# A two-layer graph network with a slice-attention block: node degrees by a product, an early weight fold, and a last chunk finished in two halves

## The chip, the cores and the metric

The kernel runs on one core of a Trainium2 chip. Its engines are TensorE (PE, matrix products; PEld is its weight load), VectorE (DVE), ScalarE (ACT), GpSimd (POOL) and SyncE (SP, which here only issues transfers). The metric is the device time of one run in microseconds (us); lower is better.

## The reference, cut to what matters

There are 3125 nodes with 256 channels and 53125 directed edges sorted by destination, self loops included.

```python
def _sage_conv(x, src, dst, W_proj, b_proj, W_l, b_l, W_r):
    xp = jax.nn.relu(x @ W_proj + b_proj)
    msg_sum = jax.ops.segment_sum(xp[src], dst, num_segments=n)
    cnt = jax.ops.segment_sum(jnp.ones_like(dst, dtype=x.dtype), dst, num_segments=n)
    aggr = msg_sum / jnp.maximum(cnt, 1.0)[:, None]
    out = aggr @ W_l + b_l + x @ W_r
    norm = jnp.linalg.norm(out, axis=-1, keepdims=True)
    return out / jnp.maximum(norm, EPS)
...
h = jax.nn.relu(_sage_conv(layernorm(x), src, dst, ...layer 1...))
x = x + _sage_conv(h, src, dst, ...layer 2...)
...
# slice attention on layernorm(x): the slice weights need
x_mid = (x @ W_x + b_x) per head
slice_weights = softmax((x_mid @ W_slice + b_slice) / clip(temperature, 0.1, 5.0))
...
```

The in-degree `cnt` of every node divides the sums of both layers. `W_x`, `W_slice` and the temperature can be multiplied together before any node is seen: the kernel calls that product the fold.

## The kernel before

The nodes stand in 25 tiles of 125 (`T`, `TN`); a chunk is four tiles (`CT`), so there are six chunks (`CH`) and one tile, `LAST` = 24, left over; `EARLIER` = 20 is the first tile of the last full chunk. Each engine runs a program of its own that is written out by hand; semaphores tie them together, and each engine takes its instructions strictly in the order of that program.

**The front.** For each tile a step `front(n)` is written in every engine's program. DVE normalizes rows (`norm_x`, `row_stats_x`), splits them into a high half (ACT, `rows_high`) and a low half (`row_lows`, on DVE or, for the tiles of `LOWS_BY_POOL`, on POOL), SP transposes the halves by DMA (`turn`, into `hT`), PE multiplies (`project`: lines 926 and 932; `times_wl`: line 941), ACT evicts (`projected`, `high`), DVE makes the low half of the message rows (`low`, line 1620) and adds the bias (`add_bias`, line 1624), and ACT's queue stores that (`store_xr`). PE's `front(n)` holds `times_wl` of tile n-2 and `project` of tile n-1.

Between these steps DVE finds each partition's edge window: POOL gathers a row of destinations (line 652), a coarse window (line 657), and ten fine windows (lines 663 and 664), and DVE waits for each of them (`row_in`, `coarse_in`, `win_in`). DVE then counts the edges of each node (`cnt`, partition p holding nodes 25p to 25p+24) and builds, with PE and ACT, the count matrix `adj` from one-hot rows (`one_hots`, `count`, `store_counts`). From tile 19 (`EARLY`) on, twelve groups of that stand inside the front.

**The fold.** PE multiplies `wxT` by `wsl` (line 975) and `bxT` by `wsl` (line 977) after `front(4)`, and spreads the temperature over the partitions by a product (line 981). DVE scales the results after its own `front(5)` (lines 1731 to 1738).

**The degrees.** The sums need the degrees in node order, tile by tile. POOL stores `cnt` to memory and reads it back, four bytes at a time, in the other order:

```python
pool.dma_start(cnt_dram.rearrange("(p c) -> p c", c=T), cnt).then_inc(cnt_out, 16)
...
pool.dma_start(rcnt[0:TN, :], cnt_dram.rearrange("(t p) -> p t", p=TN), allow_slow_non_contiguous=True).then_inc(cnt_in, 16)
```

**Layer 1.** PE sums each tile's messages (`sum_tile`: 25 products of line 1021). DVE scales by the degrees and adds (`combine`, line 1849, after a load of the stored rows by SP), ACT squares (line 1399) and takes the root (line 1404), and when all four tiles of a chunk have that, DVE scales them (`finish`, lines 1861 to 1874). In the sums of the next chunk PE then runs layer 2's `project` and `times_wl` of those four tiles, at the ninth and the seventeenth product of a sum. The tail is what is left after the last chunk: tiles 19 to 24. Layer 2's sums start with `first_sums_2` at 358.72 us, once all but one of those are done. Layer 2, the slice attention and the output follow; the change doesn't touch them.

Of the kernel before, what the change touches and what calls it, by code (L numbers as in the profile page):

```python
# [40 lines left out]
def bass_gnn_ffn_kernel(nc, x, src, dst, Wp1, bp1, Wl1, bl1, Wr1, Wp2, bp2, Wl2, bl2, Wr2,  # L41
# [83 lines left out]
    with ExitStack() as ctx:  # L125
# [324 lines left out]
        def _(sp):  # L450
# [31 lines left out]
            sp.dma_start(temp, temperature.rearrange("a h b c -> a (h b c)")).then_inc(fold_in, 16)  # L482
            sp.dma_start(wxT, W_xT).then_inc(fold_in, 16)
            sp.dma_start(wsl, W_slice).then_inc(fold_in, 16)
            sp.dma_start(bxT, b_xT).then_inc(fold_in, 16)
            sp.dma_start(bsl, b_slice.rearrange("(a g) -> a g", a=1)).then_inc(fold_in, 16)
# [430 lines left out]
        def _(pe):  # L917
# [139 lines left out]
            def layer_1(general):  # L1057
# [1103 lines left out]
```

## Time and profile before

| | us |
|---|---|
| median of 3 runs | 637.07 |
| range of the 3 runs | 635.64 to 637.29 |
| the profiled execution's own time | 636.04 |
| its span, first to last instruction | 634.5 |
| PE busy | 572.9 |
| DVE busy | 385.3 |
| ACT busy | 285.1 |
| POOL busy | 178.3 |

The span is that of the profiled execution; its own time is 1.5 us longer than the span. Busy time is not time on the path: an engine's idle time matters only where it is the one the others wait for.

### The profile page before, as it was taken

The numbers are of one execution on the slowest core, as the hardware profiler recorded it, in microseconds if no ns is written. First come the engines' busy times: TensorE is split into PE (matmuls) and PEld (weight loads), VectorE is DVE, ScalarE is ACT, GpSimd is POOL, SyncE is SP. The second block draws the span as 40 slices with busy tenths as digits, with TensorE's granted clock in tenths as the row PEclk, the third lists the DMA queues.
The fourth block names the chain that finished last, engine by engine and source line by source line (L and its number), as shares of the span: only waits on it lengthen the run. The fifth ranks groups of instructions, "written<-read, shape, count | busy, mean of one in ns | idle before, by whom it ended". The sixth has DMA issues, their size and how long they took to land. (4 is left out here: it accounts for less than half of the span.)

```text
span 634.5 us, 13567 instructions
## 1 busy us (share of the span) xinstructions
PE 572.9 (90%) x4006; PEld 419.5 (66%) x4006; DVE 385.3 (61%) x1055; ACT 285.1 (45%) x640; POOL 178.3 (28%) x241
## 2 busy tenths in 40 slices
PE   0787786899999999999997999999999999799898
PEld 0566665666676777767675665666666666577797
DVE  3757885778658676865733105323557889796432
ACT  2324465677667766666652201101134455663200
POOL 4262440001122112312313201101313466686000
PEclk9988897999999999999998899999999999899999
DMA  6654658320222122122225912133333345376165
GB/s 142 130 102 106 155 128 76 85 66 2 50 67 59 42 65 65 32 65 66 51 53 125 244 51 65 47 82 97 111 99 106 75 101 115 83 158 125 45 191 163
DMA packets 96901, 58.54 MB, mean 92 GB/s; under 512 B 63098, under 2 KB 93181, under 8 KB 96785
## 3 DMA queue, kind: packets, MB, share of 16 engines
q1 hardware_dynamic: 83837, 39.66, 28.4%
q0 software_dynamic: 5312, 11.83, 7.8%
q10 hardware_dynamic: 7700, 6.41, 3.7%
q8 instruction: 27, 0.44, 0.3%
q14 instruction: 25, 0.20, 0.1%
HBM read 27.64 MB, written 17.06 MB: 70 GB/s over the span
## 5 line engine op out<-in xcount | busy, mean ns | idle before, releaser
L1021 PE MATMUL ps<-y,adj 125*125 125x512 f16 x1250 | 300.9, 379 | 2.7 <-ACT adj L1362 1.7
L1021 PEld LDWEIGHTS ps<-y,adj 125*125 125x125 f16 (+1 forms) x1250 | 159.0, 136 | 76.5 <-ACT adj L1362 1.8
L1362 ACT ACTIVATE adj<-ps 128x500 f16<-128x500 f32 (+1 forms) x156 | 117.2, 756 | 46.4 <-PE ps L959 42.0
L1849 DVE SCALAR_TENSOR_TENSOR work<-ps,rcnt,work 125x256 f32<-125x256 f32 x100 | 48.1, 483 | 111.8 <-DMA work<-xr_scratch 63.2
L671 POOL TENSOR_TENSOR work<-work 125x256 f16<-125x256 f32 x37 | 32.5, 880 | 207.5 <-ACT work L1313 207.4
L1677 DVE TENSOR_TENSOR work<-work,low_t 128x512 f16<-128x512 f16 x157 | 68.8, 438 | 16.7 <-PE ps L959 14.8
L941 PE MATMUL ps<-wl,work 128*125 128x256 f32 x200 | 60.0, 426 | 19.8 <-ACT work L1320 10.9
L1399 ACT ACTIVATE ps<-work 125x256 f32<-125x256 f32 x50 | 19.7, 394 | 113.0 <-DVE work L1849 113.0
L959 PEld LDWEIGHTS ps<-work 128*128 128x128 f16 x628 | 49.1, 99 | 31.8 <-DVE work L1678 4.8
L1678 DVE TENSOR_TENSOR work<-work,key_t 128x500 f16<-128x500 f16 x157 | 64.8, 413 | 0.0
L959 PE MATMUL ps<-work 128*128 128x125 f16 x628 | 62.8, 222 | 1.1 <-DVE work L1678 0.7
L926 PE MATMUL ps<-work,wp 128*128 128x125 f16 x600 | 45.9, 232 | 17.3 <-DMA work<-work 14.2
L926 PEld LDWEIGHTS ps<-work,wp 128*128 128x128 f16 x600 | 40.5, 105 | 28.6 <-DMA work<-work 12.3
L941 PEld LDWEIGHTS ps<-wl,work 128*125 128x125 f32 x200 | 38.0, 205 | 31.1 <-ACT work L1320 19.6
L932 PE MATMUL ps<-wr,work 128*125 128x256 f16 x300 | 44.7, 289 | 0.0
L1106 PE MATMUL ps<-adj 128*125 128x512 f16 x150 | 38.3, 392 | 5.8 <-ACT adj L1494 5.8
L873 POOL TENSOR_TENSOR adj<-adj 125x512 f32<-125x512 f32 x24 | 26.3, 1096 | 41.2 <-DVE adj L2013 41.2
L1320 ACT ACTIVATE work<-ps,bias_p 128x125 f32<-128x125 f32 x100 | 30.5, 357 | 10.9 <-PE ps L926 10.7
L932 PEld LDWEIGHTS ps<-wr,work 128*125 128x125 f16 x300 | 34.7, 148 | 0.0
L1288 PE MATMUL ps<-y,adj 128*125 128x256 f16 x300 | 33.0, 273 | 1.1 <-DVE y L2113 1.1
L1288 PEld LDWEIGHTS ps<-y,adj 128*125 (+1 forms) x300 | 32.7, 137 | 1.5 <-DVE y L2113 1.5
L1624 DVE SCALAR_TENSOR_TENSOR work<-ps,bias_l 125x256 f32<-125x256 f32 x50 | 20.7, 415 | 19.4 <-PE ps L932 14.9
(217 smaller groups left out, 677.4 us busy)
## 6 DMA issues: line engine op xcount, KB each, us to landing
work<-in_x SPq DMA_DIRECT2D x50, 112.0 KB
work<-xr_scratch SPq DMA_DIRECT2D x50, 112.0 KB
adj<-x_scratch SPq DMA_DIRECT2D x50, 112.0 KB
xr_scratch<-work POOLq DMA_DIRECT2D x25, 125.0 KB, 2.6
x_scratch<-work POOLq DMA_DIRECT2D x25, 125.0 KB, 2.2
xr_scratch<-work ACTq DMA_DIRECT2D x25, 112.0 KB
out<-adj ACTq DMA_DIRECT2D x25, 112.0 KB
y_scratch<-work POOLq DMA_DIRECT2D x20, 125.0 KB, 2.5
```

What stands on the lines that cost most here:

```text
L671: pool.tensor_tensor(halves[0:TN, par, C:2 * C], src, halves[0:TN, par, 0:C], ALU.subtract).then_inc(lows_ready, 1)
L926: last = pe.matmul(ps[:, 5, mc * TN:(mc + 1) * TN], wp[:, b, kc, mc * P:(mc + 1) * P], hT[:, par, a * KC + kc, 0:TN], start=(a, b, kc) == ...
L932: last = pe.matmul(ps[0:TN, 7, 0:C], hT[:, par, a * KC + kc, 0:TN], wr[:, b, kc, :], start=(a, b, kc) == steps[0], stop=(a, b, kc) == step ...
L941: last = pe.matmul(ps[0:TN, 6, 0:C], xpT[:, par, kc, :], wl[:, kc, :], start=(kc == 0), stop=(kc == 1))
L959: last = pe.matmul(ps[:, bank, a * KEYS:(a + 1) * KEYS], oh_low[:, slot * 2 + a // 2, :, a % 2], oh_key[:, slot * 2 + a // 2, :, a % 2], s ...
L1021: last = pe.matmul(ps[0:TN, j % AGG_BANKS[k], :], adj[0:TN, t, bass.ds(TN * n, TN)], y[0:TN, t, :], start=(t == 0), stop=(t == LAST))
L1106: pe.matmul(to, f_xT[t % 2][:, a, kc, :], wxs[b][:, kc, :], start=(kc + a + b == 0), stop=False)
L1288: last = pe.matmul(ps[0:TN, j, 0:C], turned_weights(t, TN)[:, a * PAIRS + k, :], t_half[:, b, k, :], start=(a, b, k) == terms[0], stop=(a, ...
L1362: act.activation(adj[:, :, bass.ds(g * SUB * D5, SUB * D5)].rearrange("p s (q d) -> p q s d", q=SUB), ps[:, BANK[q % GC], 0:SUB * KEYS].re ...
L1677: dve.tensor_tensor(oh_low[:, pairs], iota_low.unsqueeze(1).to_broadcast(to[0]), one[0], ALU.is_equal)
L1678: dve.tensor_tensor(oh_key[:, pairs], iota_key.unsqueeze(1).to_broadcast(to[1]), one[1], ALU.is_equal).then_inc(oh_ready, 1)
L1849: last = dve.scalar_tensor_tensor(out=o, in0=ps[0:TN, j % AGG_BANKS[k], half * C:(half + 1) * C], scalar=rcnt[0:TN, bass.ds(n, 1)], in1=o, ...
```

## The change

It has three parts. The degrees go into node order by a product on PE: DVE spreads `cnt` into `cnt_q`, a 125 by 125 matrix, PE multiplies it by a constant 0/1 matrix `of_tile`, and DVE reads the result from PSUM; the store to memory and the gather are gone, and POOL now also does the low halves of tiles 20 and 21. The fold's loads are issued before those of `Wl1` and the biases, its products stand first on PE, and DVE's scaling stands after `front(0)`; the temperature is spread over 8 columns, not 512. In the last full chunk of layer 1, tiles 20 and 21 are rooted and scaled while tile 23 is summed (`part_norms`, `part_rows`), tiles 22 and 23 later; PE's steps for tiles 19 and 20 stand inside the sum of tile 24 (`LAST_STEPS`: after which product, which step).

```diff
+    LAST_STEPS = {3: (0, -1), 8: (1, -1), 14: (0, 0), 20: (1, 0)}
-    LOWS_BY_POOL = [n for n in range(T) if n >= 11 and n not in (20, 21)]
+    LOWS_BY_POOL = [n for n in range(T) if n >= 11]
...
 @block.sync
             load_weights(w_raw[:, 1], Wr1, w_raw_in[0])
+            sp.dma_start(temp, temperature.rearrange("a h b c -> a (h b c)")).then_inc(fold_in, 16)
+            sp.dma_start(wxT, W_xT).then_inc(fold_in, 16)
+            sp.dma_start(wsl, W_slice).then_inc(fold_in, 16)
+            sp.dma_start(bxT, b_xT).then_inc(fold_in, 16)
+            sp.dma_start(bsl, b_slice.rearrange("(a g) -> a g", a=1)).then_inc(fold_in, 16)
             load_weights(wl[:, :, :], Wl1, weights_in)
...
             turn(1, EARLIER + 1, 1)
+            turn(1, EARLIER + 2, 0)
...
             sp.wait_ge(agg_done[0], T)
...
-                for n in ((EARLIER + 2, EARLIER + 3), (LAST,), ())[piece]:
+                for n in ((EARLIER + 3,), (LAST,), ())[piece]:
...
 @block.gpsimd
-            pool.wait_ge(edge_steps, BY_EDGES["cnt_rows"])
-            pool.dma_start(cnt_dram.rearrange("(p c) -> p c", c=T), cnt).then_inc(cnt_out, 16)
-            front_lows(17, 18, 19)
-            pool.wait_ge(cnt_out, 16)
-            pool.dma_start(rcnt[0:TN, :], cnt_dram.rearrange("(t p) -> p t", p=TN), allow_slow_non_contiguous=True).then_inc(cnt_in, 16)
-            front_lows(*range(20, T))
+            front_lows(*range(15, T))
...
 @block.tensor
-            pe.wait_ge(weights_in, 16 * 3)
-            pe.wait_ge(w_lows, 2)
-            for n in range(1, 5):
-                front(n, n % 2, (n - 1) // 2)
-
             pe.wait_ge(fold_in, 16 * 5)
...
             pe.wait_ge(rt_row, 1)
-            pe.wait_ge(edge_steps, BY_EDGES["r0"])
-            pe.matmul(ps[:, 3, :], ones[0:1, :], rtemp_row.rearrange("a h g -> a (h g)"), start=True, stop=True).then_inc(rt_done, 1)
-            front(5, 1, 2)
+            pe.matmul(ps[:, 3, H:2 * H], ones[0:1, :], rtemp, start=True, stop=True).then_inc(rt_done, 1)
+            pe.wait_ge(weights_in, 16 * 3)
+            pe.wait_ge(w_lows, 2)
+            for n in range(1, 6):
+                front(n, n % 2, (n - 1) // 2)
...
-            pe.matmul(ps[0:1, 3, 0:1], cnt_row, ones[0:TN, 0:1], start=True, stop=True).then_inc(total_done, 1)
+            pe.matmul(ps[0:1, 3, 0:1], cnt_row, ones[0:TN, 0:1], start=True, stop=True)
+            pe.matmul(ps[0:TN, 3, T:2 * T], cnt_q.rearrange("p q c -> p (q c)"), of_tile, start=True, stop=True).then_inc(total_done, 1)
...
-                sum_tile(0, CH, 0, general, lambda t: next_steps(CH, 0, t))
-                project(1, EARLIER, 0, EARLIER // 2)
-                for n in range(EARLIER + 1, LAST):
-                    project(1, n, n % 2, n // 2)
-                    times_wl(1, n - 1, (n - 1) % 2)
-                times_wl(1, LAST - 1, (LAST - 1) % 2)
+                def last_steps(t):
+                    if t in LAST_STEPS:
+                        after, n = LAST_STEPS[t][0], EARLIER + LAST_STEPS[t][1]
+                        if after:
+                            times_wl(1, n, n % 2)
+                        else:
+                            project(1, n, n % 2, n // 2)
+
+                sum_tile(0, CH, 0, general, last_steps)
+                project(1, EARLIER + 1, 1, EARLIER // 2)
+                times_wl(1, EARLIER + 1, 1)
+                project(1, EARLIER + 2, 0, EARLIER // 2 + 1)
+                project(1, EARLIER + 3, 1, EARLIER // 2 + 1)
+                times_wl(1, EARLIER + 2, 0)
+                times_wl(1, EARLIER + 3, 1)
...
 @block.scalar
+            def part_norms(j0, j1):
+                act.wait_ge(sq_done[0], EARLIER + j1)
+                act.activation(nrm[:, j0:j1], ss[:, j0:j1], ACT.Sqrt).then_inc(nrm_ready[0], 1)
...
+                        if is_chunk(ch, CH - 1) and (j, t) == (2, 20):
+                            part_norms(0, 2)
+                        if is_chunk(ch, CH - 1) and (j, t) == (3, 20):
+                            late_rows(EARLIER)
...
 @block.vector
             weight_lows(0, [(w[:, 0], w[:, 1]) for w in (wp, wr)])
             dve.wait_ge(consts, 5)
+            dve.tensor_scalar(from5, past5, 0.0, None, ALU.is_ge)
+            dve.wait_ge(fold_in, 16 * 5)
+            c.link(dve.tensor_scalar(rtemp, temp, 0.1, 5.0, ALU.max, ALU.min))
+            c.link(dve.scalar_tensor_tensor(out=of_tile, in0=past5, scalar=float(D5), in1=from5, op0=ALU.is_lt, op1=ALU.mult))
+            dve.reciprocal(rtemp, rtemp).then_inc(rt_row, 1)
+            c.link(dve.tensor_tensor(from5, past5, of_tile, ALU.mult))
+            c.link(dve.tensor_reduce(in_tile, from5, AX_X, ALU.add))
+            dve.tensor_scalar(of_q, q_of, in_tile, None, ALU.is_equal)
             dve.wait_ge(row_in, 16)
...
             front(0, 0, 2)
+            dve.wait_ge(fold_done, 1)
+            dve.wait_ge(rt_done, 1)
+            dve.tensor_copy(rtemp_all, ps[:, 3, H:2 * H]).then_inc(rt_ready, 1)
...
+            last.then_inc(fold_ready, 1)
...
             dve.wait_ge(weights_in, 16 * 3)
             front(1, 1, 2)
...
-            dve.tensor_reduce(cnt_row, cnt, AX_X, ALU.add).then_inc(edge_steps, 1)
+            dve.tensor_reduce(cnt_row, cnt, AX_X, ALU.add)
+            dve.tensor_tensor(cnt_q, of_q, cnt.unsqueeze(1).to_broadcast([TN, D5, T]), ALU.mult).then_inc(edge_steps, 1)
...
             dve.wait_ge(total_done, 1)
+            c.link(dve.tensor_scalar(rcnt[0:TN, :], ps[0:TN, 3, T:2 * T], 1.0, None, ALU.max))
+            dve.reciprocal(rcnt[0:TN, :], rcnt[0:TN, :]).then_inc(rcnt_ready, 1)
             dve.tensor_scalar(covered[0:1, 0:1], ps[0:1, 3, 0:1], float(E), None, ALU.is_equal).then_inc(edge_steps, 1)
...
+            def part_rows(j0, j1):
+                dve.wait_ge(nrm_ready[0], CH if j0 == 0 else CH + 1)
+                c.link(dve.tensor_scalar(nrm[:, j0:j1], nrm[:, j0:j1], EPS_NORM, 1 / UNIT, ALU.max, ALU.mult))
+                c.link(dve.reciprocal(inv[:, j0:j1], nrm[:, j0:j1]))
+                for j in range(j0, j1):
+                    dve.tensor_scalar(o_t[:, j, :], o_t[:, j, :], inv[:, j:j + 1], 0.0, ALU.mult, ALU.max).then_inc(h_ready, 1)
```

PE's program at its beginning, before: the last two fronts ahead of the fold (lines 926, 932 and 941), the fold (lines 975, 977 and 981), and the step behind it.

```order
L941 MATMUL ps<-wl,work 125x256 x2
L926 MATMUL ps<-work,wp 128x125 x12
L932 MATMUL ps<-wr,work 125x256 x6
L975 MATMUL ps<-adj 128x64 x16
L977 MATMUL ps<-adj 1x64 x8
L981 MATMUL ps<-adj 128x512
L941 MATMUL ps<-wl,work 125x256 x2
```

And now, from PE's first product on; the same lines are numbered 930, 936 and 945 in the front, and 974, 976 and 979 in the fold.

```order
L970 MATMUL ps<-adj 125x1
L974 MATMUL ps<-adj 128x64 x16
L976 MATMUL ps<-adj 1x64 x8
L979 MATMUL ps<-adj 128x8
L930 MATMUL ps<-work,wp 128x125 x12
L936 MATMUL ps<-wr,work 125x256 x6
```

The fold has moved from behind four tiles' projections to ahead of the first. On DVE, before, its scaling stands behind `front(5)`:

```order
L1643 TENSOR_TENSOR work<-work 125x256
L1624 SCALAR_TENSOR_TENSOR work<-ps,bias_l 125x256
L1731 COPY adj<-ps 128x512
L1734 TENSOR_TENSOR adj<-ps,adj 128x512 x2
L1736 TENSOR_TENSOR adj<-ps,adj 1x512
L1738 TENSOR_TENSOR adj<-adj 1x512
```

And now on DVE, between the last instruction of `front(0)` (line 1660) and the first two of `front(1)`:

```order
L1660 TENSOR_TENSOR work<-work 125x256
L1731 COPY adj<-ps 128x8
L1734 TENSOR_TENSOR adj<-ps,adj 128x512 x2
L1737 TENSOR_TENSOR adj<-ps,adj 1x512
L1739 TENSOR_TENSOR adj<-adj 1x512
L1630 RECIPROCAL work<-work 125x1
L1633 TENSOR_SCALAR work<-work 125x256
```

It now stands ahead of the normalization of tile 2. The third place is PE's tail of layer 1; before, from the last products of tile 23 with the first ten of tile 24 (x17) on:

```order
L1021 MATMUL ps<-y,adj 125x512 x17
L926 MATMUL ps<-work,wp 128x125 x12
L932 MATMUL ps<-wr,work 125x256 x6
L1021 MATMUL ps<-y,adj 125x512 x8
L941 MATMUL ps<-wl,work 125x256 x2
L1021 MATMUL ps<-y,adj 125x512 x7
L926 MATMUL ps<-work,wp 128x125 x12
L932 MATMUL ps<-wr,work 125x256 x6
L926 MATMUL ps<-work,wp 128x125 x12
L932 MATMUL ps<-wr,work 125x256 x6
L941 MATMUL ps<-wl,work 125x256 x2
```

And now, from the same product on (line 1023 is the sum's):

```order
L1023 MATMUL ps<-y,adj 125x512 x11
L930 MATMUL ps<-work,wp 128x125 x12
L936 MATMUL ps<-wr,work 125x256 x6
L1023 MATMUL ps<-y,adj 125x512 x5
L945 MATMUL ps<-wl,work 125x256 x2
L1023 MATMUL ps<-y,adj 125x512 x6
L930 MATMUL ps<-work,wp 128x125 x12
L936 MATMUL ps<-wr,work 125x256 x6
L1023 MATMUL ps<-y,adj 125x512 x6
L945 MATMUL ps<-wl,work 125x256 x2
L1023 MATMUL ps<-y,adj 125x512 x4
```

Tile 19's projection stands six products earlier, and tile 20's steps stand inside the sum instead of behind it.

## Rows read from the trace of the kernel before

**Rows 1.** Stretches of the span: busy us of each engine, granted clock, DMA share, GB/s

```profile
130.00:140.00 10.00, 9.93 (x73) 6.57 (x72) 7.37 (x22) 6.99 (x12) 0.00 (x0) 1.00 0.15 49
sum 140.00, PE 100.35 PEld 80.23 DVE 97.16 ACT 65.18 POOL 41.96; mean PE 7.17 PEld 5.73 DVE 6.94 ACT 4.66 POOL 3.00
```

**Rows 2.** Instructions in order of time, 4 to 23 us: start, us, idle before, releaser

```profile
4.05 0.46 SPq L469 DMA_DIRECT2D wl<-in_Wl  x1
...
12.38 0.57 SPq L483 DMA_DIRECT2D adj<-in_W_xT  x1
...
14.56 0.38 DVE L1698 CAST adj<-adj 125x425 f32<-125x425 int32 x1 [2.73 <-DMA adj<-in_dst,adj]
...
15.23 1.42 PE L926 MATMUL ps<-work,wp 128*128 128x125 f16 x12 [6.83 <-DMA work<-work]
...
22.06 0.43 DVE L1708 CAST adj<-adj 125x512 f32<-125x512 int32 x1 [1.82 <-DMA adj<-in_dst,adj]
```

**Rows 3.** Instructions in order of time around the fold, 32 to 59 us

```profile
32.86 3.78 PE L975 MATMUL ps<-adj 64*128 64x64 f32 x32
...
41.45 0.42 DVE L1620 TENSOR_TENSOR y<-ps,y 125x256 f16<-125x256 f32 x1 [5.04 <-ACT y L1330]
...
42.96 1.21 POOL L664 DMA_INDIRECT adj<-in_src,adj  x1 [0.30 <-issue]
43.12 0.68 DVE L1731 COPY adj<-ps 128x512 f32<-128x512 f32 x1
...
46.36 0.14 DVE L1613 RECIPROCAL work<-work 125x1 f32<-125x1 f32 x1
...
58.49 0.48 DVE L1746 TENSOR_SCALAR adj<-adj 125x640 int32<-125x640 int32 x1
```

**Rows 4.** Transfers by line: count, KB each, median us from issue to landing

```profile
wl<-in_Wl SPq DMA_DIRECT2D x1, 256.0 KB, 4.2
...
work<-work SPq DMA_TRANSPOSE x50, 3.1
...
adj<-in_dst,adj POOLq DMA_INDIRECT x7, 5.4
...
rcnt<-cnt_scratch POOLq DMA_DIRECT2D x1, 12.2 KB, 15.8
```

**Rows 5.** Instructions in order of time, 90 to 121 us

```profile
90.67 3.83 POOL L702 DMA_DIRECT2D rcnt<-cnt_scratch  x1
...
91.68 1.13 PE L941 MATMUL ps<-wl,work 128*125 128x256 f32 x4 [1.12 <-DVE covered L1767]
...
111.26 1.11 PE L941 MATMUL ps<-wl,work 128*125 128x256 f32 x4
...
114.14 0.65 DVE L1776 TENSOR_SCALAR rcnt<-rcnt 125x25 f32<-125x25 f32 x1
...
120.06 1.08 PE L941 MATMUL ps<-wl,work 128*125 128x256 f32 x4
```

**Rows 6.** Two stretches of 2 us, columns as in the first group

```profile
14.00:16.00 2.00, 0.77 (x8) 0.80 (x9) 1.33 (x5) 0.00 (x0) 0.00 (x0) 1.00 1.15 252
...
100.00:102.00 2.00, 1.10 (x4) 0.64 (x4) 0.25 (x1) 1.16 (x3) 0.00 (x0) 1.00 1.05 47
```

**Rows 7.** Instructions in order of time, the tail of layer 1, 331 to 366 us

```profile
331.94 3.83 PE L1021 MATMUL ps<-y,adj 125*125 125x512 f16 x17
...
336.04 0.83 PE L926 MATMUL ps<-work,wp 128*128 128x125 f16 x12 [0.26 <-DMA work<-work]
...
343.06 0.83 PE L926 MATMUL ps<-work,wp 128*128 128x125 f16 x12 [1.42 <-DMA work<-work]
...
347.48 1.42 PE L926 MATMUL ps<-work,wp 128*128 128x125 f16 x12 [2.92 <-ACT work L1320]
...
357.79 1.10 PE L941 MATMUL ps<-wl,work 128*125 128x256 f32 x4 [1.08 <-DVE y L1620]
...
358.72 7.07 PE L1021 MATMUL ps<-y,adj 125*125 125x512 f16 x32
```

More of the change, by code:

```diff
@@ L245, in bass_gnn_ffn_kernel @@
         rtemp = r.take([1, H])
-        rtemp_row = r.take([1, H, G])
-        rtemp_all = r.take([P, HG])
+        rtemp_all = r.take([P, H])
+        past5 = r.take([TN, T])
+        from5 = r.take([TN, T])
+        of_tile = r.take([TN, T])
+        in_tile = r.take([TN, 1])
+        q_of = r.take([TN, D5, T])
+        of_q = r.take([TN, D5, T])
+        cnt_q = r.take([TN, D5, T])
         wxs_o = r.take([P, KC, HG])
@@ L438, in bass_gnn_ffn_kernel, with is_chunk @@
         PIECES = (0, 8), (8, 16), (16, EARLIER)
+        def is_chunk(ch, which):
+            return isinstance(ch, int) and ch == which
         def is_last(n):
@@ L481, in _ @@
             turn(0, 0, 0)
[L482 to L486, printed above, removed]
             sp.wait_ge(xn_ready, 2)
@@ L643, in _ @@
             pool.iota(base5, [[D5, 5]], base=0, channel_multiplier=T, **small)
+            pool.iota(past5, [[-D5, T]], base=0, channel_multiplier=1, **small)
+            pool.iota(q_of, [[1, D5], [0, T]], base=0, channel_multiplier=0, **small)
             pool.iota(own, [[1, T]], base=0, channel_multiplier=T, **small).then_inc(consts, 1)
@@ L1703, in _ @@
             front(0, 0, 2)
+            dve.wait_ge(fold_done, 1)
+            dve.wait_ge(rt_done, 1)
+            dve.tensor_copy(rtemp_all, ps[:, 3, H:2 * H]).then_inc(rt_ready, 1)
+            dve.wait_ge(rt_ready, 1)
+            for kc in range(KC):
+                last = dve.tensor_tensor(wxs_o[:, kc, :].rearrange("p (h g) -> p h g", h=H), ps[:, kc, :].rearrange("p (h g) -> p h g", h=H),
+                                         rtemp_all.unsqueeze(2).to_broadcast([P, H, G]), ALU.mult)
+            last.then_inc(fold_ready, 1)
+            c.link(dve.tensor_tensor(bxs_t, ps[0:1, 2, :].rearrange("p (h g) -> p h g", h=H),
+                                     bsl.unsqueeze(1).to_broadcast([1, H, G]), ALU.add))
+            dve.tensor_tensor(bxs_o, bxs_t, rtemp.unsqueeze(2).to_broadcast([1, H, G]), ALU.mult).then_inc(fold_ready, 1)
             dve.wait_ge(weights_in, 16 * 3)
@@ L1719, in _ @@
             front(3, 1, 3)
-            dve.wait_ge(fold_in, 16 * 5)
-            c.link(dve.tensor_scalar(rtemp, temp, 0.1, 5.0, ALU.max, ALU.min))
-            c.link(dve.reciprocal(rtemp, rtemp))
-            dve.tensor_copy(rtemp_row, rtemp.unsqueeze(2).to_broadcast([1, H, G])).then_inc(rt_row, 1)
             front(4, 0, 4)
@@ L1727, in _ @@
             front(5, 1, 4)
-            dve.wait_ge(fold_done, 1)
-            dve.wait_ge(rt_done, 1)
-            dve.tensor_copy(rtemp_all, ps[:, 3, :]).then_inc(rt_ready, 1)
-            dve.wait_ge(rt_ready, 1)
-            for kc in range(KC):
-                last = dve.tensor_tensor(wxs_o[:, kc, :], ps[:, kc, :], rtemp_all, ALU.mult)
-            last.then_inc(fold_ready, 1)
-            c.link(dve.tensor_tensor(bxs_t, ps[0:1, 2, :].rearrange("p (h g) -> p h g", h=H),
-                                     bsl.unsqueeze(1).to_broadcast([1, H, G]), ALU.add))
-            dve.tensor_tensor(bxs_o, bxs_t, rtemp_row, ALU.mult).then_inc(fold_ready, 1)
             with dve.Fori(0, 2) as i:
@@ L1774, in _ @@
                 if n == EARLY + 4:
-                    dve.wait_ge(cnt_in, 16)
-                    c.link(dve.tensor_scalar(rcnt[0:TN, :], rcnt[0:TN, :], 1.0, None, ALU.max))
-                    dve.reciprocal(rcnt[0:TN, :], rcnt[0:TN, :]).then_inc(rcnt_ready, 1)
                     dve.wait_ge(rcnt_ready, 1)
+                    dve.wait_ge(edge_steps, BY_EDGES["covered"])
                     is_covered = dve.value_load(covered[0:1, 0:1], min_val=0, max_val=1)
@@ L1858, in finish @@
                 if part is None or part.start == 0:
-                    dve.wait_ge(nrm_ready[k], ch + 1)
+                    dve.wait_ge(nrm_ready[k], ch + 1 + (k == 0 and is_chunk(ch, CH)))
                     if k == 0:
@@ L1898, in chunk @@
                             low(1, CT * (ch - 1) + j - 2, y_half)
+                        if is_chunk(ch, CH - 1) and (j, t) == (3, 5):
+                            part_rows(0, 2)
                         if t == 11 and j > 0:
@@ L1936, in late_low @@
                 low(1, n, y[0:TN, n, :])
+            low(1, EARLIER - 2, y_half)
+            combine(0, CH - 1, CT - 1, LAST - 1)
+            next_bias(EARLIER - 1)
+            part_rows(2, CT)
+            low(1, EARLIER - 1, y_half)
+            combine(0, CH, 0, LAST)
             late_bias(EARLIER)
+            late_low(EARLIER)
+            finish(0, CH, 1)
             late_bias(EARLIER + 1)
-            late_low(EARLIER)
+            late_low(EARLIER + 1)
             late_bias(EARLIER + 2)
-            late_low(EARLIER + 1)
             late_bias(EARLIER + 3)
```

38 lines of the change are left out of this document (13 added, 25 removed).

## The prediction

> **What bounds the kernel now.** I read the stretches of 10 us first. Once the front is over, PE is nearly always busy: 9.93 of 10 us at 130 [rows 1]. In the first 140 us together it is busy 100.35, with DVE at 97.16 [rows 1]: neither fills the time, so there it is waits between engines that cost, and a saved microsecond in the front starts everything behind it a microsecond earlier. I then read the front in order of time for the idle stretches that the change touches. There are three. PE waits 6.83 us for the first transposed rows, at 15.23 [rows 2]. DVE waits 5.04 us at 41.45 for a result that PE makes only after the fold, and then scales the fold from 43.12 to 46.36 [rows 3]. Between 91.68 and 111.26 PE starts `times_wl` of tile 17 and of tile 21, 19.6 us for four tiles, where the next three tiles (to 120.06) take 2.93 each; the degree gather is issued at 90.67 and lands 15.8 us later [rows 4, 5], and in it the DMA engines are full while they move little (share 1.05, 47 GB/s at 100 to 102 [rows 6]). Last I read the end of layer 1, where PE idles between products [rows 7].
>
> **The fold.** Taken out of the middle, it gives back DVE's wait of 5.04 and its scaling, 46.36 - 43.12 = 3.24: 8.3 us. DVE's other work there runs in the same order, and the wait doesn't come back: with the fold gone PE has tile 3's projection result in hand before DVE asks.
>
> What it costs at the beginning: five load issues, about 0.5 each (0.57 for `W_xT`), now stand ahead of `Wl1` at 4.05 [rows 2]. `Wl1` and the biases move back some 2.6 us; nobody needs them before 15.23. The fold's data should land like `Wl1` did, 4.2 us after issue [rows 4], plus the other 256 KB at the 252 GB/s of 14 to 16 us [rows 6], 1.0: issued near 4.5, in hand near 9.8. PE then has 32 entries at 118 ns (3.78 for 32 [rows 3]) and 16 smaller ones at no more: 5.7 us, done at 15.5 at the rate of 32.86. Early products are slower: twelve take 1.42 at 15.23, and 0.83 at 336.04 [rows 2, 7]. At 1.7 times throughout the fold takes 9.7 and ends at 19.5. The first projection waits for its rows to 15.23 anyway, so PE loses 0.3 to 4.3 there; I take a mix of the rates, done near 17.
>
> By the Trainium skill (TensorE: Matmul & The Clock Gate, Part 1) the throttled level is the default, 1.2 GHz against 2.4, and only activity lifts it; this speaks against putting the fold where PE has been idle, and with twice the fast price, by that page, the fold would end near 21 and the kernel some 4 us later than my sum. The 1.42 against 0.83 is the trace's form of it, though the stretch at 14 to 16 prints a granted clock of 1.00 [rows 6].
>
> DVE's seven new small operations (125x25 to 125x125, at most 0.65 for one such [rows 5], mostly a third of that) stand where DVE waits 2.73 for the gathered row, at 14.56 [rows 2]: hidden, if the fold's data has landed by 12. The scaling is paid after `front(0)`. It is the 3.24 less about 0.5 (the copy has 8 columns, not 512): 2.75, against the 1.82 that DVE idles before 22.06 [rows 2]. So DVE is 0.9 late from there. `front(0)` ends near 17.3 (22.06 less the idle 1.82 and one front of some 3.0, a fourth of 58.49 - 46.36 [rows 3]), so a fold done at 17 makes it wait for nothing; at 19.5 it adds 2.2. Behind the waiting DVE are tile 2's normalization, then ACT's evictions and PE's `times_wl` of tile 0, so all are late by the same. What is late next: the coarse window's arithmetic and with it the ten gathers on POOL, whose last is issued at 42.96. At 0.9 later and 5.4 to land [rows 3, 4] it is in by 49.3; DVE asks at 58.49 now and at about 51.1 then. That caps this term at 9.2. Net: -8.3 + 0.9 = **-7.4** (bounds -9.2 and -3).
>
> **The degrees.** Without the gather the four tiles from 91.68 should take what neighbours take. The three after it take 2.93 each but hold fewer one-hot groups and less normalization; I take 3.15, so 12.6 for 19.6: **-7.0** (bounds -7.9 at 2.93 each, and -4 if half of the slowness is other traffic). Added: one DVE operation for `cnt_q`, a second small product on PE, and `max` and reciprocal moved ahead of `covered`, for which PE waited 1.12 at 91.68 [rows 5]. At 0.3 each, nearest to half the 0.65 of the old one in the full-DMA stretch: **+0.9** (0.6 to 1.6). Taking 0.65 away at 114.14 I count at nothing, since the value read behind it stays. Tiles 20 and 21 move two short operations from DVE to POOL, which is otherwise idle once the gather's 3.83 us of issue are gone: nothing (-0.5 to +0.5).
>
> **The tail.** From 331.94 to 358.72 PE idles 0.26, 1.42, 2.92 and 1.08 at the four marked places, and the products after the longest idle run slowly, 1.42 for 0.83 [rows 7]. Inside the longer sum, tile 20's steps fill the 1.42 and the 2.92. About 2.2 us of products at the slow rate come back to the fast one: 2.2 x 0.7 = 1.6. Gained: 5.9. Against it: tile 19's projection now stands after 11 of the 17 products (3.83/17 = 0.225 each), at 334.4, and its rows still land at 336.04: a wait of 1.6 for 0.26, +1.3. Tile 21's second half waits for tile 20's bias, which DVE has behind `combine` of tile 24; that must wait for the sum that now ends later, by all of the inserted work: +0.9, and a further 0.5 for ACT's eviction behind the squares. Tile 23's transpose is issued only after tile 21's projection and behind a load of message rows; at 3.1 to land [rows 4] PE waits about 1.4 for it (0 to 3). The 1.08 stays. Net: 5.9 - 1.3 - 1.4 - 1.4 = **-1.8** (bounds -4 and +1).
>
> **Sum.** -7.4 - 7.0 + 0.9 - 1.8 = -15.3. The profiled execution's own time is 636.04 (span 634.5 and 1.5 around it): 620.7. The median of the runs is 1.0 above that execution, inside their spread, so I say **621**.
>
> **Rivals.**
> 1. *The early fold runs slowly or late.* Every entry at the slower rate, or the data 2 us later, and DVE waits at `fold_done`: 2 to 5 us of the fold's term are lost. For it: 1.42 for twelve products at 15.23. Against: the fold itself keeps PE busy, and at 32.86 it ran fast. 624 to 626.
> 2. *The gather is not all of the slow stretch.* The rows of x, the transposes and the stores go on; if the four tiles still take 4 each, 3.4 are lost: 624. Against: the stretch's engines are full at 47 GB/s and the slowness ends where the gather lands, 106.5.
> 3. *The fold's data holds up everything: no change or slower.* That transfer's landing is not shown: it was issued at 12.38 and first used at 32.86, up to 20.5 us later [rows 2, 3]. If it really takes that long, it is in at 25, the fold ends after 31, and DVE, which now waits for `fold_in` before the gathered row and for `fold_done` before tile 2, is 15 to 17 late: 636 to 638. It decides from a landing near 24 on. Against: 252 GB/s at 14 to 16, right after the issue.
> 4. *The tail gives nothing:* the transposes of 19 and 23 eat it. 622.5; inside the forecast's range.
>
> **How the numbers follow.** The forecast with rival 4, a gain of 13 to 18 (618 to 623): 0.56. Rival 1: 0.18. Rival 2: 0.12. Both together, 627 to 630: 0.04. More gain than that, down to 614, if the fold's term reaches its cap and the tail its bound: 0.07. Rival 3: 0.03. The range 615 to 628 leaves out the far ends of the last three, under 2 in 10. About 0.3%, 1.9 us, is what a measurement of this kernel can tell from no change: faster by more 0.97, same 0.015, slower 0.015.
>
> **What would show it.** Right: PE's fold between about 10 and 17 with the first projection within 2 us of 15.23; no wait of DVE over 1 us for ACT near 35; DVE's window arithmetic (58.49) near 51; four tiles from `covered` in under 13 us, DMA share below 0.8 there; the first sum some 13 us earlier than now; from tile 24's first product to the first sum of layer 2 about 2 us less. Wrong: DVE waiting long for the fold before tile 2; DVE waiting for the windows at 51; the four tiles still near 4 us each; PE idle at tile 19's and tile 23's projections for more than 4 us together.

## The result, and the profile after

The changed kernel takes **628.16 us** (626.68 to 637.39, 4 runs) against 637.18 for the one before: a ratio of 0.9856, 95% interval 0.9824 to 0.9888. That is 9 us faster; 621 was forecast, 615 to 628 as the range. The longest of the four ran disturbed, and the ratio leaves it out. The profiled execution's own time is 629.17, its span 627.6, so the two profiles differ by 6.9, against the 15.3 of the sum.

The first group to read again is that of the beginning. In order of time, 4 to 26 us of the changed kernel, and two later rows to compare:

```profile
4.41 0.56 SPq L486 DMA_DIRECT2D adj<-in_W_xT  x1
...
6.29 0.44 SPq L489 DMA_DIRECT2D adj<-in_b_slice  x1
...
11.35 7.08 PE L974 MATMUL ps<-adj 64*128 64x64 f32 x32 [3.89 <-DMA adj<-in_b_slice]
...
18.37 1.86 PE L976 MATMUL ps<-adj 64*1 64x64 f32 x16
...
20.68 1.44 PE L930 MATMUL ps<-work,wp 128*128 128x125 f16 x12
20.85 0.17 DVE L1731 COPY adj<-ps 128x8 f32<-128x8 f32 x1 [3.06 <-PE ps L979]
...
23.57 0.14 DVE L1630 RECIPROCAL work<-work 125x1 f32<-125x1 f32 x1
...
25.37 0.42 DVE L1744 CAST adj<-adj 125x512 f32<-125x512 int32 x1
...
44.69 1.46 PE L930 MATMUL ps<-work,wp 128*128 128x125 f16 x12
...
47.83 0.82 PE L930 MATMUL ps<-work,wp 128*128 128x125 f16 x12
```

The fold's data is used at 11.35, not 9.8, and its 32 entries take 7.08 where they took 3.78 [rows 3]. The fold is done near 20.8, not 17. So the first projection starts at 20.68 (15.23 in [rows 2]) and DVE waits 3.06 for TensorE. With the scaling behind that, the coarse window is read 3.3 later than before (25.37 against 22.06 [rows 2]), where 0.9 was forecast.

The middle, 30 to 60 us:

```profile
38.90 0.42 DVE L1641 SCALAR_TENSOR_TENSOR work<-ps,bias_l 125x256 f32<-125x256 f32 x1 [2.12 <-DMA xr_scratch<-work]
...
45.69 0.42 DVE L1637 TENSOR_TENSOR y<-ps,y 125x256 f32 x1 [1.18 <-ACT y L1341]
...
46.61 1.21 POOL L676 DMA_INDIRECT adj<-in_src,adj  x1 [0.30 <-issue]
...
56.43 0.48 DVE L1768 TENSOR_SCALAR adj<-adj 125x640 int32<-125x640 int32 x1
```

The wait of 5.04 is gone, as is the scaling [rows 3]. But the last window gather is issued at 46.61 (42.96 before), a store of xr now holds DVE for 2.12, and the window arithmetic starts at 56.43: 2.1 earlier than 58.49, where 51 was forecast.

The degrees, 82 to 116 us:

```profile
84.04 0.28 DVE L1786 TENSOR_TENSOR adj<-adj 125x125 f32<-125x125 f32 x1
...
91.04 0.40 PE L1001 MATMUL ps<-adj 125*125 125x25 f32 x2
...
92.01 0.42 DVE L1641 SCALAR_TENSOR_TENSOR work<-ps,bias_l 125x256 f32<-125x256 f32 x1 [1.17 <-DMA xr_scratch<-work]
...
92.96 1.13 PE L945 MATMUL ps<-wl,work 128*125 128x256 f32 x4 [1.52 <-DVE covered L1792]
...
106.30 1.13 PE L945 MATMUL ps<-wl,work 128*125 128x256 f32 x4 [0.49 <-ACT work L1331]
...
115.45 1.08 PE L945 MATMUL ps<-wl,work 128*125 128x256 f32 x4
```

Four tiles take 106.30 - 92.96 = 13.3 in place of 19.6 [rows 5]. In stretches of 2 us (columns as in [rows 1]), the DMA engines' share beside them, 0.54 in the last line here, is half of the old 1.05 [rows 6]:

```profile
14.00:16.00 2.00, 2.00 (x11) 2.00 (x11) 1.20 (x4) 0.00 (x0) 0.00 (x0) 1.00 0.04 7
44.00:46.00 2.00, 2.00 (x16) 1.62 (x15) 0.82 (x3) 0.69 (x2) 1.70 (x2) 0.50 1.07 165
100.00:102.00 2.00, 2.00 (x22) 1.80 (x22) 1.96 (x7) 1.01 (x2) 0.00 (x0) 1.00 0.54 130
```

The first of these lines has TensorE busy all the time with the slow fold, and the granted clock printed is 1.00. That 1.00 is no reading: the trace's own record of the clock begins only at 29.35, with a rise to 1.00 (in the kernel before at 28.16), and ahead of it 1.00 is printed for want of an entry. The times of the products say which level it was. Twelve products of the projection take 1.44 at 20.68, 1.46 at 44.69, where the clock is recorded at 0.50 (1.2 GHz), and 0.82 at 47.83, where it is recorded at 1.00 (2.4 GHz). So the early fold ran at the lower level.

The tail of layer 1, 320 to 362 us:

```profile
327.91 2.54 PE L1023 MATMUL ps<-y,adj 125*125 125x512 f16 x11
...
331.01 0.83 PE L930 MATMUL ps<-work,wp 128*128 128x125 f16 x12 [0.57 <-DMA work<-work]
...
341.52 0.87 PE L936 MATMUL ps<-wr,work 128*125 128x256 f16 x6 [0.77 <-DVE work L1641]
...
347.97 0.83 PE L930 MATMUL ps<-work,wp 128*128 128x125 f16 x12 [3.04 <-DMA work<-work]
...
351.41 1.10 PE L945 MATMUL ps<-wl,work 128*125 128x256 f32 x4 [1.08 <-DVE y L1637]
...
352.34 7.07 PE L1023 MATMUL ps<-y,adj 125*125 125x512 f16 x32
```

From the same products (the last seven of tile 23) to the first sum of layer 2 it is now 352.34 - 327.91 = 24.43, before 26.78 [rows 7]. The waits of 1.42 and 2.92 became one of 3.04 for tile 23's rows and one of 0.77 for a bias.

So the span's 6.9 come apart by marks of both traces. To `times_wl` of tile 9 (60.57; 62.63 before): -2.1. From there to that of tile 17 (32.4; 29.05 before): +3.3. From tile 17 to the first sum of layer 1 (118.46; 123.07): -5.9. The sums of layer 1: +0.6. The tail: -2.35. Layer 2 and the rest: -0.5.

### The profile page after: what moved, and what is told of

Same layout as the page of the kernel before. It is cut to its first block and busy times, and to the rows that moved or that the text cites. A ratio compares the mean times of both kernels' runs of the same rounds, so it can differ in the third digit from the quotient of the medians.

```text
span 627.6 us, 13578 instructions
## 1 busy us (share of the span) xinstructions
PE 572.3 (91%) x4008; PEld 421.4 (67%) x4008; DVE 383.9 (61%) x1060; ACT 284.5 (45%) x641; POOL 175.3 (28%) x243
## 2 busy tenths in 40 slices
DMA packets 96693, 58.49 MB, mean 93 GB/s; under 512 B 62906, under 2 KB 92973, under 8 KB 96577
## 5 line engine op out<-in xcount | busy, mean ns | idle before, releaser
L945 PE MATMUL ps<-wl,work 128*125 128x256 f32 x200 | 56.6, 407 | 18.9 <-ACT work L1331 15.1
L945 PEld LDWEIGHTS ps<-wl,work 128*125 128x125 f32 x200 | 36.5, 196 | 28.8 <-ACT work L1331 19.4
L930 PE MATMUL ps<-work,wp 128*128 128x125 f16 x600 | 44.5, 228 | 9.5 <-DMA work<-work 9.4
L930 PEld LDWEIGHTS ps<-work,wp 128*128 128x128 f16 x600 | 38.9, 102 | 19.6 <-DMA work<-work 13.7
L1331 ACT ACTIVATE work<-ps,bias_p 128x125 f32<-128x125 f32 x100 | 30.5, 357 | 17.2 <-PE ps L930 17.0
L1324 ACT ACTIVATE work<-work 125x256 f16<-125x256 f32 x50 | 20.4, 408 | 30.2 <-DVE work L1633 30.1
```

Of the source, the lines that this page charges most:

```text
L930: last = pe.matmul(ps[:, 5, mc * TN:(mc + 1) * TN], wp[:, b, kc, mc * P:(mc + 1) * P], hT[:, par, a * KC + kc, 0:TN], start=(a, b, kc) == ...
L945: last = pe.matmul(ps[0:TN, 6, 0:C], xpT[:, par, kc, :], wl[:, kc, :], start=(kc == 0), stop=(kc == 1))
```

## The experiments

Theory A: the fold ends late and that alone spoils its term. Theory B: transfers, the window gathers' above all, hold the fronts with or without it. After the first four runs, theory A': the early place costs as much as the old one did. Ratios are to the kernel before, with 95% intervals; tile times are starts of `times_wl`; the window arithmetic is DVE's first operation on the ten windows, the first sum PE's first product in the sums of layer 1. One table holds the marks of all profiles (us):

| kernel | fold's 32 entries | tile 2 | window arithmetic | tile 9 | tile 17 | first sum |
|---|---|---|---|---|---|---|
| before | 3.78 at 32.86 | 30.48 | 58.49 | 62.63 | 91.68 | 123.07 |
| changed | 7.08 at 11.35 | 34.20 | 56.43 | 60.57 | 92.96 | 118.46 |
| d1, changed again | 7.08 at 13.28 | 36.27 | 56.93 | 61.07 | 93.00 | 118.54 |
| c1, fold back | 3.78 at 32.46 | 30.08 | 56.56 | 60.70 | 91.78 | 115.84 |
| e3, c1 again | 3.78 at 32.69 | 30.31 | 57.22 | 61.36 | 92.18 | 116.33 |
| c2, fold's move alone | 7.08 at 12.82 | 35.34 | 58.56 | 62.70 | 91.67 | 123.18 |
| c3, scaling later | 7.09 at 14.45 | 35.00 | 57.09 | 61.23 | 91.79 | 117.08 |
| c4, products ahead | 7.09 at 15.39 | 38.43 | 59.81 | 63.95 | 93.59 | 117.72 |
| d2, no fold | none | 30.16 | 51.58 | 55.72 | 85.22 | 109.19 |
| d3, short fold | 2 wide ones | 31.93 | 54.49 | 58.64 | 89.06 | 112.51 |
| d4, five gathers | 7.09 at 12.08 | 35.11 | 55.54 | 59.68 | 90.59 | 115.69 |
| e1, fold in pieces | 3.67 and 2.00 | 31.56 | 54.20 | 58.34 | 87.99 | 112.11 |
| e2, wide products ahead | 5.73 at 12.03 | 33.70 | 56.73 | 60.87 | 89.97 | 113.94 |

**c1: the fold put back.**

```diff
+            for n in range(1, 5):
+                front(n, n % 2, (n - 1) // 2)
             pe.wait_ge(fold_in, 16 * 5)
...
-            for n in range(1, 6):
-                front(n, n % 2, (n - 1) // 2)
+            front(5, 1, 2)
```

with its loads behind the first `turn`, its scaling behind `front(5)`, as before.

> The changed kernel with the fold put back at its old place (its loads, its products and its scaling); the product for the degrees and the new tail stay. Theory A (the early fold ends late, near 20.75 us instead of 17, and that alone spoils its term): the move is still worth about 4 us, so without it the kernel is slower than the changed one by 4, near 632. Theory B (transfers: the stretch in which the fold stood is also the one in which ten window gathers load the DMA engines, so the fronts wait for rows and stores there with or without the fold): the move is worth 0 to 2 us, near 628 to 630. Both: from the product that follows covered, four tiles in under 14 us.

Measured: 625.92 (624.97 to 633.3), 0.9827 (0.9746 to 0.9908). Not slower than the changed kernel: theory A's 632 is wrong. DVE's old wait is there again:

```profile
40.62 0.42 DVE L1638 TENSOR_TENSOR y<-ps,y 125x256 f16<-125x256 f32 x1 [4.54 <-ACT y L1342]
```

and still the first sum comes at 115.84, earlier than the changed kernel's. Four tiles from 91.78 take 12.1.

**c2: the move alone.** The kernel before, with the three fold hunks of the change.

> The kernel before with the fold's move alone (loads, products, scaling with the 8-column factor); degrees by gather and the old tail. Theory A: 4 us faster than before, near 633. Theory B: 0 to 2 us faster, 635 to 637; in its profile the fronts between 36 and 50 us wait for rows and for the stores of xr.

Measured: 635.89 (634.10 to 640.38), 0.9964 (0.9934 to 0.9994), about 2 us faster: theory A's 633 is missed, theory B's 635 to 637 met, and PE does wait for rows there, 2.86 at 41.84. The marks at tile 9, tile 17 and the first sum are those of the kernel before within 0.11, so the front gives nothing in this profile; its execution was one of the longest of the ten (639.99), and where the 2 us of the others come from is not shown.

**c3: DVE's scaling later.** The block from `dve.wait_ge(fold_done, 1)` on moved behind `front(3)`.

> The changed kernel, but DVE scales the fold only ahead of front(4), so it doesn't wait for it behind front(0); TensorE's early products stay. DVE reaches front(1) near 17.7 instead of 23.6, the window gathers start near 29 instead of 32.9. Theory A: the front ends 3 to 4 us earlier, 624 to 625. Theory B: the earlier gathers collide with the fronts all the same, 627 to 629.

Measured: 626.94 (625.72 to 628.03), 0.9805 (0.9755 to 0.9855). It doesn't decide: in the profiled execution the data came so late that TensorE itself, not DVE, held the fronts:

```profile
14.45 7.09 PE L974 MATMUL ps<-adj 64*128 64x64 f32 x32 [5.83 <-DMA adj<-in_b_slice]
```

**c4: TensorE kept busy ahead of the fold.**

```diff
+            for _ in range(18):
+                pe.matmul(ps[:, 0, 0:G], ones, ones[:, 0:G], start=True, stop=True)
             pe.wait_ge(fold_in, 16 * 5)
```

> The changed kernel with 18 extra products of ones on TensorE between the r0 product and the fold, whose results are overwritten by the fold. If the early fold is slow because TensorE was idle before it, its 32 entries now take near 3.8 us instead of 7.08 and it ends near 17.3; if the rate has another cause, 7.08 stays. With a fast fold, theory A: DVE no longer waits for it, 3 us less, near 625; theory B: 627 to 629.

Measured: 634.39 (630.68 to 636.37), 0.9915 (0.9884 to 0.9947).

```profile
7.54 7.92 PE L972 MATMUL ps<-adj 128*128 128x64 f32 x36
15.39 7.09 PE L976 MATMUL ps<-adj 64*128 64x64 f32 x32
```

TensorE was busy from 7.54 on, and the fold was as slow as ever. Being busy with these products ahead of it did not raise the rate (e2 below tries others); the record of the clock begins, with a rise to 1.00, at 34.67. The extra products end after the data is there, so tile 2 is 4.2 later; by the first sum nothing of that is left. The rest of this program, 633.1 - 117.72, took 515.4, where c1's took 509.0: 2.9 of that arose in the sums of layer 1, 2.1 in their tail and 1.4 behind.

**d1: the changed kernel once more.** No edit.

> The changed kernel once more, without an edit, to stand beside the others: 626 to 629 us by both theories. With c1 near 626 this measures what the fold's move is worth beside the degrees and the tail: theory A' (the move gives back in the middle what it takes at the beginning, so it is worth nothing or a little less) expects a ratio to the kernel before equal to that of c1 within 0.3%.

Measured: 629.54 (627.29 to 631.37), 0.9845 (0.9802 to 0.9888). The data landed 1.9 later than in the first profile; by tile 9 only 0.5 of that remains. The ratio is within 0.3% of c1's, as theory A' expected.

**d2: no fold at all.** Loads, products, scaling and the factor's operations taken out, and on GpSimd, ahead of the window gathers:

```diff
+            pool.memset(wxs_o, 0.0).then_inc(fold_ready, 1)
+            pool.memset(bxs_o, 0.0).then_inc(fold_ready, 1)
```

> The changed kernel with the fold left out altogether: its five loads, its products, DVE's scaling; GpSimd sets the two results to zero instead. It bounds what taking the fold out of the middle can give. Theory A' (start): TensorE's first projection starts near 14.5, DVE is never late, and the first one-hot sum comes near 109, that is 7 us or more before c1's 115.8. Theory B (traffic): the tiles 2 to 6, beside the window gathers, take 15 us as in the changed kernel, and the first sum comes no earlier than 113, 0 to 3 us before c1's.

Measured: 621.47 (619.01 to 621.70), 0.9716 (0.9661 to 0.9772). In order of time, at its beginning (21.72 is the coarse window), its window arithmetic and its first sum:

```profile
14.51 1.42 PE L927 MATMUL ps<-work,wp 128*128 128x125 f16 x12 [6.75 <-DMA work<-work]
...
21.72 0.43 DVE L1716 CAST adj<-adj 125x512 f32<-125x512 int32 x1 [1.69 <-DMA adj<-in_dst,adj]
...
30.16 1.13 PE L942 MATMUL ps<-wl,work 128*125 128x256 f32 x4 [2.25 <-ACT work L1318]
...
51.58 0.48 DVE L1740 TENSOR_SCALAR adj<-adj 125x640 int32<-125x640 int32 x1
...
109.19 0.42 PE L1010 MATMUL ps<-y,adj 125*125 125x512 f16 x1 [1.67 <-ACT adj L1360]
```

The window arithmetic is 6.9 earlier than before, close to the forecast's 51, with all ten gathers in place, and tiles 2 to 6 take 13.3. The first sum at 109.19 is what theory A' expected; theory B's bound of 113 falls. The early fold's cost is then 56.43 - 51.58 = 4.85 at this mark in the changed kernel, and 5.35 in d1. Against c1 and e3, which differ from d2 in the fold alone, leaving it out gives 4.98 and 5.64: that is what the fold at its old place costs.

**d3: the same fold with few products.** The results are those of one head for all eight.

```diff
-                for h in range(H):
-                    last = pe.matmul(ps[:, kc, h * G:(h + 1) * G], wxT[:, h, kc * P:(kc + 1) * P], wsl, start=True, stop=True)
+                pe.matmul(ps[:, kc, :].rearrange("p (h g) -> p h g", h=H), wxT[:, 0, kc * P:(kc + 1) * P],
+                          wsl.unsqueeze(1).to_broadcast([D, H, G]), start=True, stop=True)
```

> The changed kernel with 3 wide products (8 times the same head) in place of the fold's 48, so its results are those of one head; all loads, the scaling and the order stay. The fold ends some 5 us earlier. Theory A': DVE waits no longer behind front(0), the window gathers start 3 us earlier and the front ends 3 us earlier, 624 to 625. Theory B: 0 to 1 us earlier, 626 to 628.

Measured: 627.02 (626.73 to 629.55), 0.9826 (0.9770 to 0.9882).

```profile
11.98 3.78 PE L973 MATMUL ps<-adj 64*128 64x512 f32 x4 [4.31 <-DMA adj<-in_b_slice]
...
18.34 0.16 DVE L1731 COPY adj<-ps 128x8 f32<-128x8 f32 x1
...
23.39 0.43 DVE L1744 CAST adj<-adj 125x512 f32<-125x512 int32 x1 [0.45 <-DMA adj<-in_dst,adj]
...
54.49 0.48 DVE L1768 TENSOR_SCALAR adj<-adj 125x640 int32<-125x640 int32 x1
```

DVE no longer waits for the fold, reads the coarse window at 23.39 and starts the window arithmetic at 54.49. The fold ends 2.7 earlier, not 5 (the first projection is at 18.00 against 20.68), and 1.9 of the 4.85 goes with that. The other 2.9 stays with the loads, the scaling and the 6 us that the products still take on TensorE (11.98 to 18.00); no run divides it.

**d4: five window gathers out.**

```diff
-                pool.indirect_dma_start(win_s[:, i, :], None, src_1, at).then_inc(win_in, 16)
```

> The changed kernel with five of the ten window gathers left out (those of the source nodes, whose tile is set to zero), so the counts of edges are wrong and the time between tiles 2 and 6 shows what the gathers cost. Theory B: tiles 2 to 6 in 13 us or less instead of 15.3, the front 2 to 3 us shorter. Theory A': 15 us still, the front as long as the changed kernel's within 1 us.

Measured: 629.86 (627.55 to 631.40), 0.9850 (0.9792 to 0.9907). Tiles 2 to 6 take 14.5, between the changed kernel's 15.3 and d1's 14.1. So five gathers less don't shorten the fronts there. The first sum comes 2.8 before the changed kernel's, which theory B asked of the front, but only 0.9 of that stands at the window arithmetic; the rest arises behind tile 9, where the profiles differ by more among themselves.

**e1: the fold in three pieces.**

```diff
+            front(1, 1, 0)
+            pe.wait_ge(fold_in, 16 * 5)
+            fold(0)
+            front(2, 0, 0)
+            front(3, 1, 1)
+            fold(1)
+            front(4, 0, 1)
...
+            front(5, 1, 2)
```

(`fold(kc)` is one half of the 16 large products; the small ones stand behind `front(4)`, the loads behind the biases, the scaling behind `front(5)`.)

> Degrees by product and the new tail as in the changed kernel, but the fold's 24 products stand in three pieces between TensorE's first fronts (behind front(1), front(3) and front(4)), its loads behind Wl1 and the biases, and DVE scales it where it did before. Theory A' (the fold costs where something waits for it, at the beginning as in the middle): tile 0 to 2 start within 1 us of c1's (18.4, 25.4, 30.1), DVE's wait of 4.5 us before the scaling is under 2, the first sum comes 2 to 3 us before c1's 115.8, and the time is 622 to 625. The rival, that TensorE's work itself is what costs in the fronts (three pieces delay it as much as one): no gain over c1, 625 to 627.

Measured: 628.22 (624.24 to 629.72), 0.9825 (0.9795 to 0.9855).

```profile
17.99 3.67 PE L975 MATMUL ps<-adj 64*128 64x64 f32 x16
...
29.05 2.00 PE L975 MATMUL ps<-adj 64*128 64x64 f32 x16
```

DVE scales from 38.68 without a wait. The first sum comes at 112.11, 3.7 before c1's, even earlier than expected, and TensorE's work as such isn't the price. (Tiles 0 to 2 are later than c1's by 3.2, 1.3 and 1.5, where at most 1 was expected; the first piece ran at the slow rate.) The window arithmetic, at 54.20, is still 2.6 behind d2's, and DVE's scaling takes 2.7 (38.68 to 41.38). The time missed the 622 to 625 expected: the runs spread over 5.5 us, and against e3 beside it on the same chip the intervals overlap.

**e2: other products ahead.**

```diff
+            pe.wait_ge(consts, 6)
+            for _ in range(16):
+                pe.matmul(ps[:, 0, 0:2 * P], iota_low.rearrange("p a b -> p (a b)")[:, 0:P],
+                          iota_low.rearrange("p a b -> p (a b)"), start=True, stop=True)
```

> The changed kernel with 16 products of 128x256 f16 on TensorE between the r0 product and the fold; their results are overwritten. Another kind of work than in c4, which ran some 8 us before the fold and left its rate as it was. If earlier work of this kind raises TensorE's rate, the 32 entries of the fold take less than 7.08 (near 3.8 at best), the fold ends near 17.5 and the kernel takes 625 to 627; if not, 7.08 again and 628 to 631.

Measured: 629.87 (627.14 to 632.12), 0.9867 (0.9838 to 0.9895).

```profile
7.43 3.21 PE L973 MATMUL ps<-work 128*128 128x256 f16 x16
12.03 5.73 PE L977 MATMUL ps<-adj 64*128 64x64 f32 x32 [1.38 <-DMA adj<-in_b_slice]
17.69 1.86 PE L979 MATMUL ps<-adj 64*1 64x64 f32 x16
```

Its granted clock, in stretches of 2 us:

```profile
12.00:14.00 2.00, 1.97 (x16) 1.97 (x16) 1.05 (x6) 0.00 (x0) 0.00 (x0) 0.89 1.49 158
14.00:16.00 2.00, 2.00 (x11) 2.00 (x11) 0.65 (x2) 0.00 (x0) 0.00 (x0) 0.50 0.13 33
```

Here the record of the clock begins at 10.13, still within the added products, with a rise to 1.00; TensorE then idles 1.38, and from 13.55 to 30.61 the clock is recorded at 0.50. In its stretch of 14 to 16 us stand as many entries, 11, as in the changed kernel's, where 1.00 is printed. So the first part of the fold ran fast and the rest, with the small products, at the lower level: 1.4 us won on TensorE, none of it to be seen at the window arithmetic or in the time.

**e3: c1 once more.** No edit to it.

> c1 once more (degrees and tail, fold at its old place), to stand beside the others: 625 to 627 by theory A' (the move is worth nothing or a little less than nothing); were the move worth its 7.4 us of the sum, near 635.

Measured: 629.57 (626.12 to 630.26), 0.9849 (0.9827 to 0.9871). With c1, the changed kernel and d1 that makes 0.9827 and 0.9849 without the move, 0.9856 and 0.9845 with it: the move is worth nothing that these runs can tell.

## Why the prediction was wrong

**Beginning of the fold: the step that failed.** "DVE is 0.9 late from there" measured 4.85 and 5.35 (changed kernel and d1 against d2, at the window arithmetic). What failed in it is "a mix of the rates, done near 17": the entries ran at the slow rate throughout, and the data came 1.6 later than 9.8, so the fold ended near 20.8 and DVE waited 3.06 for it. (The forecast counted the landing from the issue near 4.5; the wait is for all five loads, and the last is issued at 6.29.) This is rival 1 in both its halves; its price of 2 to 5 was too low, since in the end the whole term went.

DVE's own part was forecast about rightly. In the changed kernel the 1.82 that DVE idled ahead of 22.06 is filled, and so is another wait of the kernel before:

```profile
18.93 0.43 DVE L1604 BATCH_NORM_STATS2 work<-work 125x6 f32<-125x256 f32 x1 [0.60 <-DMA work<-in_x]
```

3.06 of waiting and 2.72 of scaling (20.85 to 23.57) less these two are 3.4, and the coarse window is 3.3 late. In d3, without the wait, it is 1.3 late, near the 0.9. Behind d2 it is 3.65 late in the changed kernel and 1.67 in d3; both are another 1.2 behind by the window arithmetic, and why is not shown.

The row that should have decided was in hand, the first projection's 1.42 against 0.83 [rows 2, 7]. The prediction set against it the 1.00 that is printed at 14 to 16 us [rows 6], and that is no reading of the clock: in the kernel before the record begins at 28.16.

By the Trainium skill (TensorE: Matmul & The Clock Gate, Part 1), the throttled level is the default; the prediction's estimate by it put the fold's end near 21 and the kernel 4 us above the sum. The trace agrees: the products ahead of the first recorded rise take the times of a stretch at 0.50, and the fold ends near 20.8. That the end comes out so near is partly luck: the data was 1.6 late, and the fold took 9.3, not the estimate's 11.4. The Trainium skill adds there that activity releases the throttle. In e2 the first rise came during the added products, at 10.13; in c4, with TensorE busy from 7.54 to 27.45, it came only at 34.67, and why the two differ is not shown.

**Middle of the fold: the mechanism right, the size too high.** Forecast 8.3; with no fold at all the window arithmetic moves by 6.9 (d2). And c1 shows that part of this needs no move: with the fold in its old place it starts 1.9 earlier than before, e3 1.3. The slimmer factor (8 columns instead of 512) is an edit of c1 that could give this, but no run tries it alone. So taking the fold out of the middle gives 5.0 to 5.6, and putting it at the beginning costs 4.85 to 5.35. The move's term, -7.4 in the sum, is 56.43 and 56.93 with the move against 56.56 and 57.22 without: between -0.8 and +0.4 at this mark. At the first sum the two with the move are even 2.1 to 2.7 later, and in the time the move is worth nothing.

**Degrees: right.** The four tiles from 17 take 12.1 to 13.4 in the eleven profiles with the product, mean 12.6, as forecast. From tile 17 to the first sum it is 31.39 before and 31.51 in c2, both with the gather; the eleven take 23.5 to 25.5, mean 24.5: -6.9, forecast -7.0. Rival 2, that the gather isn't all of the slow stretch, is wrong.

**The added degree operations: +0.9 was low, inside its bounds.** From tile 9 to tile 17 the two profiles with the gather take 29.05 and 28.97, the eleven others 29.1 to 32.4, mean 30.5: +1.5, and +3.3 in the changed kernel's profile. The mean's part lies where the new operations stand, between tile 14 and tile 17: 9.90 and 9.63 with the gather, 10.6 to 11.9 with the product, mean 11.4. The operations themselves are short (0.28, 0.40, 0.17 and 0.32). From tile 9 to tile 14 the mean is that of the kernel before (19.2 against 19.15). The changed kernel and d1 have the longest stretches, and in both DVE waits there over 2 us for a store of xr (2.93 and 2.17 near 71.4), which c1 and e3 don't show. Why those stores land late stays open: e2 has the same early fold and took 29.1.

**Tail: right in the net, by errors that cancel.** It is -2.35 in the changed kernel's profile against -1.8. The three costs came to 4.1, as forecast, but not one by one: tile 23's wait is 3.04, not 1.4, and beyond the 0 to 3 given; tile 19's 0.57, not 1.6; the wait for tile 20's bias 0.77, not 1.4. And the tail is not the same in every profile. With the old order it takes 26.78 and 26.96 (c2); with the new one 24.0 to 24.4 in six profiles (c1 24.36, c3 23.99) and 25.7 to 26.5 in five (c4, d1, d2, d4, e2), mean 25.05. PE waits 2.9 to 3.4 for tile 23's rows in all eleven; in the five the granted clock falls to 0.50 at the end of that wait or within 1.3 us behind it, as in d1:

```profile
348.43 0.97 PE L930 MATMUL ps<-work,wp 128*128 128x125 f16 x12 [3.09 <-DMA work<-work]
...
350.00:352.00 2.00, 2.00 (x8) 1.49 (x6) 0.42 (x1) 0.07 (x1) 0.49 (x1) 0.50 1.25 297
```

So the new order has an idle stretch of about 3 in place of the 2.92, and slow products behind it in five profiles of eleven. Rival 4 is wrong in the six and not far off in the five.

**Rival 3** needed a landing near 24: measured 11.35 to 14.45, wrong.

With the measured terms in place of the forecast ones (about 0, -6.9, +1.5, and -1.8 in the mean of the tail) the sum is -7.2: 628.8 from 636.04.

## What to carry to other kernels

Idle time of an engine is only free when the work put into it ends before somebody waits: cost a moved block at the rate and the landing that the rows of its new place show, not at those of its old one. Read the rate from the products' own times there; a clock printed ahead of its first record says nothing. Bound such a move by a kernel without the block: d2 gave the size of the whole prize, and with c1 it showed that the move won none of it. When parts of a change are forecast with different confidence, undo the least certain one first; here the simpler kernel without the fold's move is as fast.

## What the runs showed of the hardware

- The fold's entries took 7.08 to 7.09 in the six profiles that have them at 11 to 16 us, right after 8 us of other products too (c4), and 3.78 at 32 us. In twelve profiles the trace's record of the granted clock begins with a rise to 1.00 at 24.9 (d2) to 34.7 us (c4), and in e2 at 10.1; the 1.00 printed ahead of that is no reading, since products there take the times that go with a recorded 0.50. In c4, where TensorE had been busy longest, the projections reached their faster rate at 35.04, in c1 at 26.92.
- In the tail of layer 1 PE waits 2.9 to 3.4 us for one tile's rows; in five of eleven profiles the granted clock is then recorded at 0.50, and the tail takes 25.7 to 26.5 instead of 24.0 to 24.4.
- Five loads issued in the same order were first used at 11.35 to 14.45 in the profiles of the changed kernel, c2, c3, d1 and d4; the last of the five is issued at 6.28 or 6.29 in each.
- From the first sum to the end, programs with the same instructions there took from 508.3 (e3) to 515.4 (c4): a spread of 7.1, nearly the fold's whole term, so a gain in the front of 3 us is not resolved by a handful of runs.
